# One-core ViT tower: projection weights loaded later under their own semaphore, set-up work reordered, head sums in PSUM

### Which function is being tuned?

```python
# tokens: 196 per image, 768 values each, projected to 192
xp = pad(x, 8)
x_cat = x + xp[:, :, :-16, :-16] + xp[:, :, :-16, 16:] + xp[:, :, 16:, 16:] + xp[:, :, 16:, :-16]
t = patches_of_16x16(x_cat)                              # [64, 196, 768]
t = (t - mean(t)) * rsqrt(var(t) + EPS) * gamma + beta
h = einsum('bnp,dp->bnd', t, W) + b                      # [64, 196, 192]

# attention: 12 heads of 16, q and k normed in each head
qkv = layernorm(h) @ qkv_weight.T
q, k, v = split_heads(qkv)
attn = softmax(norm(q) * 16 ** -0.5 @ norm(k).T)
h = h + merge_heads(attn @ v) @ proj_weight.T

# experts: one of three for each image, by its mean token
y = layernorm(h)
scores = softmax(mean(y, axis=1) @ Wg.T)
e = argmax(scores)
out = h + scores[e] * (gelu(y @ W1[e] + b1[e]) @ W2[e] + b2[e])
```

### What was edited?

- SP issues 24 small loads of the projection weights and the load of the gate weights one step later, behind the load of image 1, and they count on a new semaphore, `later_weights_in`.
- TensorE sums the q, k and v weights directly after the patch weights' columns, and the product with beta comes behind them.
- VectorE centres the patch weights ahead of its blanks (memsets). The sums over each head of the q and k weights (`qkv_gs`) lie in PSUM bank `Z` where they lay in SBUF.
- The split of the projection weights and the fixed rows of `x2` move from the set-up into VectorE's steps, behind the token statistics of image 1 and of image 2.
- Waits follow: TensorE begins its steps once the patch weights are centred, and waits for the bias and the later weights where they are used.

```diff
--- before.py
+++ after.py
@@ -182,7 +182,6 @@
         beta_cols = take(128, CB, T)
         tok_b = take(T, D)
         qkv_raw = take(128, 2, 3 * D)
-        qkv_gs = take(128, 2, 2 * HEADS)
         proj_raw = take(128, 3, D)
 
 
@@ -224,6 +223,7 @@
         a_den = W[:, 384:384 + 3 * BLOCKS].rearrange("p (g b) -> p g b", g=3)
         attn = W[:, 0:3 * BLOCKS * HD].rearrange("p (g b e) -> p g b e", g=3, e=HD)
 
+        qkv_gs = Z[:, 0:4 * HEADS].rearrange("p (k g) -> p k g", k=2)
         qk_var = YZ[0:T, :, 2 * D:2 * D + 2 * HEADS]
         qk_t = YZ[0:T, :, 2 * D + 2 * HEADS:2 * D + 4 * HEADS]
 
@@ -235,6 +235,8 @@
 
         tok_in = sem("tok_in")
         weights_in = sem("weights_in")
+        later_weights_in = sem("later_weights_in")
+        weights_high = sem("weights_high")
         const_ready = sem("const_ready")
         blanks_ready = sem("blanks_ready")
         setup_dve = sem("setup_dve")
@@ -323,7 +325,7 @@
         block = ctx.enter_context(nc.Block())
 
         CONSTS = 5
-        WEIGHTS = 6 + 2 * HEADS
+        WEIGHTS, LATER_WEIGHTS = 5, 2 * HEADS + 1
         BLANKS = 8
         LEAD_IN, LAG = 6, 2
         assert B % 4 == 0
@@ -407,17 +409,20 @@
                 sp.dma_start(qkv_raw[KC:LEAD, 0], qkvW[0:LEAD - KC, 1]).then_inc(weights_in, 16)
                 for rows in (slice(0, TAIL), slice(TAIL, 2 * TAIL)):
                     sp.dma_start(qkv_raw[rows, 1], qkvW[LEAD - KC:KC, 1]).then_inc(weights_in, 16)
+
+            def load_later_weights():
+
                 for h in range(HEADS):
                     g, q = divmod(h, 4)
                     k, at = divmod(h * HD, KC)
                     for half in range(2):
                         sp.dma_start(proj_raw[32 * q + HD * half:32 * q + HD * (half + 1), g],
-                                     projW[at:at + HD, k]).then_inc(weights_in, 16)
-                sp.dma_start(gate_w, gateW).then_inc(weights_in, 16)
+                                     projW[at:at + HD, k]).then_inc(later_weights_in, 16)
+                sp.dma_start(gate_w, gateW).then_inc(later_weights_in, 16)
 
             def begin_experts():
 
-                sp.wait_ge(weights_ready, 1)
+                sp.wait_ge(weights_ready, 2)
                 sp.dma_start(b1_raw[B1_HIGH:B1_LOW + 1], b1.partition_broadcast(B1_LOW + 1 - B1_HIGH)).then_inc(experts_in, 16)
                 sp.dma_start(b2_all, b2.rearrange("e d -> (e d)").partition_broadcast(T)).then_inc(experts_in, 16)
                 load_expert(0)
@@ -430,6 +435,8 @@
                 load_x(im, 6)
                 if im.stands_at(-LEAD_IN):
                     load_weights()
+                if im.stands_at(1 - LEAD_IN):
+                    load_later_weights()
                 if im.stands_at(0):
                     begin_experts()
                 save_y2(im, -2)
@@ -800,6 +807,11 @@
                                         tok_gam.unsqueeze(2).to_broadcast([128, CB, D]), ALU.mult))
             self_step(dve.tensor_copy(beta_cols, tok_bet.unsqueeze(2).to_broadcast([128, CB, T])))
 
+            dve.wait_ge(setup_mm, 1)
+            self_step(dve.scalar_tensor_tensor(
+                tok_full[:, :, 0:D], X[:, 0:D].unsqueeze(1).to_broadcast([128, CB, D]), -1.0 / PD,
+                tok_full[:, :, 0:D], ALU.mult, ALU.add))
+
             for s in range(2):
                 dve.memset(val[s], 0.0).then_inc(blanks_ready, 1)
             for blank in (q_st, k_st):
@@ -810,20 +822,14 @@
             for s in range(2):
                 dve.memset(O[s][:, G:BLOCKS * 32], 1.0).then_inc(blanks_ready, 1)
 
-
-            for s in range(4):
-                dve.memset(x2[s][TAIL:128, 1, 1], 0.0).then_inc(rows_set, 1)
-            dve.wait_ge(rows_set, 4)
-            for s in range(4):
-                for row in (B1_HIGH, B1_LOW):
-                    dve.memset(x2[s][row:row + 1, 1, 1], S_ACT).then_inc(rows_set, 1)
-
-            dve.wait_ge(setup_mm, 1)
-            self_step(dve.scalar_tensor_tensor(
-                tok_full[:, :, 0:D], X[:, 0:D].unsqueeze(1).to_broadcast([128, CB, D]), -1.0 / PD,
-                tok_full[:, :, 0:D], ALU.mult, ALU.add))
-            dve.wait_ge(weights_in, WEIGHTS * 16)
-            dve.tensor_tensor(tok_bias, Y[0:T, 0:D], tok_b, ALU.add).then_inc(patch_weights_ready, 1)
+            def set_rows():
+
+                for s in range(4):
+                    dve.memset(x2[s][TAIL:128, 1, 1], 0.0).then_inc(rows_set, 1)
+                dve.wait_ge(rows_set, 4)
+                for s in range(4):
+                    for row in (B1_HIGH, B1_LOW):
+                        dve.memset(x2[s][row:row + 1, 1, 1], S_ACT).then_inc(rows_set, 1)
 
             def expert_low(e):
 
@@ -859,11 +865,18 @@
                         qkv_gs[:, k].unsqueeze(2).to_broadcast([128, 2 * HEADS, HD]), -1.0 / HD,
                         qkv_raw[:, k, 0:2 * D].rearrange("p (g e) -> p g e", e=HD), ALU.mult, ALU.add))
                 self_step(dve.tensor_scalar(qkv_w[:, 0], qkv_raw, S_W, None, ALU.mult))
+                dve.wait_ge(setup_mm, 3)
+                dve.tensor_tensor(tok_bias, Y[0:T, 0:D], tok_b, ALU.add).then_inc(patch_weights_ready, 1)
                 dve.tensor_scalar(qkv_w[0:TAIL, 1, 1], qkv_raw[0:TAIL, 1], S_W, None, ALU.mult)
                 dve.scalar_tensor_tensor(qkv_w[:, 1, 0], qkv_raw[:, 0], S_W, qkv_w[:, 0, 0], ALU.mult, ALU.subtract)
                 dve.scalar_tensor_tensor(qkv_w[TAIL:128, 1, 1], qkv_raw[TAIL:128, 1], S_W, qkv_w[TAIL:128, 0, 1],
-                                         ALU.mult, ALU.subtract)
-                self_step(dve.tensor_scalar(proj_w[:, 0], proj_raw, S_W, None, ALU.mult))
+                                         ALU.mult, ALU.subtract).then_inc(weights_ready, 1)
+
+            def prepare_projection():
+
+                dve.wait_ge(later_weights_in, LATER_WEIGHTS * 16)
+                dve.tensor_scalar(proj_w[:, 0], proj_raw, S_W, None, ALU.mult).then_inc(weights_high, 1)
+                dve.wait_ge(weights_high, 1)
                 dve.scalar_tensor_tensor(proj_w[:, 1], proj_raw, S_W, proj_w[:, 0], ALU.mult,
                                          ALU.subtract).then_inc(weights_ready, 1)
 
@@ -908,6 +921,10 @@
             @of_image
             def stats_tokens(im, d):
                 norm_stats(h0[im.slot(d, 4)], h0_ready, bn1, mv1, ln1_stat, im, d)
+                if im.stands_at(1 - d):
+                    prepare_projection()
+                if im.stands_at(2 - d):
+                    set_rows()
 
             def low(psum, dst, scale, high_done, split, im, d):
                 wait(dve, high_done, im.upto(d))
@@ -1075,8 +1092,8 @@
                 norm_qk(im, 2, 1)
                 low_a(im, 0)
 
+            prepare_weights()
             dve.wait_ge(patch_weights_ready, 1)
-            prepare_weights()
             dve.wait_ge(blanks_ready, BLANKS)
             over_images(dve, step)
 
@@ -1200,9 +1217,7 @@
             pe.wait_ge(const_ready, CONSTS)
             pe.wait_ge(setup_dve, 2)
             for c in range(CB):
-                pe.matmul(X[:, 0:D], ones[:, :], tok_full[:, c, 0:D], start=(c == 0), stop=(c == CB - 1))
-            for c in range(CB):
-                last = pe.matmul(Y[0:T, 0:D], beta_cols[:, c], tok_raw[:, c], start=(c == 0), stop=(c == CB - 1))
+                last = pe.matmul(X[:, 0:D], ones[:, :], tok_full[:, c, 0:D], start=(c == 0), stop=(c == CB - 1))
             last.then_inc(setup_mm, 1)
             pe.wait_ge(weights_in, WEIGHTS * 16)
             for sums, cols in ((W, slice(0, 2 * D)), (S[0], slice(2 * D, 3 * D))):
@@ -1211,6 +1226,10 @@
                                      start=(k == 0), stop=(k == 1))
             last.then_inc(setup_mm, 1)
 
+            for c in range(CB):
+                last = pe.matmul(Y[0:T, 0:D], beta_cols[:, c], tok_raw[:, c], start=(c == 0), stop=(c == CB - 1))
+            last.then_inc(setup_mm, 1)
+
             @of_image
             def patches_mm(im, d, j):
                 s = im.slot(d, 4)
@@ -1253,6 +1272,7 @@
             def queries_keys_mm(im, d, j):
                 if im.stands_at(-d):
                     pe.wait_ge(weights_ready, 1)
+                    pe.wait_ge(patch_weights_ready, 1)
                 wait(pe, yT_split, im.upto(d))
 
                 wait(pe, (k_ready, q_ready)[j][1], im.upto(d - 1))
@@ -1324,6 +1344,8 @@
 
             @of_image
             def project_mm(im, d):
+                if im.stands_at(-d):
+                    pe.wait_ge(weights_ready, 2)
                 wait(pe, aT_ready, im.upto(d))
 
                 wait(pe, y2T_split, im.upto(d - 1))
@@ -1347,7 +1369,7 @@
                                             ident[0:T, 0:T])
                 last.then_inc(y2T_ready, 1)
 
-            pe.wait_ge(patch_weights_ready, 1)
+            pe.wait_ge(setup_dve, 3)
 
             def step(im):
                 weigh(im, -1, 2)
@@ -1377,6 +1399,8 @@
             pe.wait_ge(y2T_high, B)
             pe.wait_ge(h1_ready, B)
```

(2 more changed lines are left out.)

### Where does the old version spend its time?

The page is one execution under the profiler, slowest core; times in us unless marked ns, Lnnn a source line. Parts: engine busy times, 40 slices in busy tenths (PEclk is TensorE's granted clock), DMA queues, the critical chain, the costliest instruction groups (busy, mean ns, idle before and its releaser), DMA issues.

```text
span 1427.3 us, 44446 instructions
## 1 busy us (share of the span) xinstructions
PE 1331.3 (93%) x14888; PEld 1117.1 (78%) x14888; DVE 1163.3 (82%) x3393; ACT 1033.9 (72%) x2377; POOL 843.9 (59%) x914
## 2 busy tenths in 40 slices
PE   4799999999999999999999999998639999999998
PEld 3577777777777777777777777776439999999998
DVE  5688888888888888888888888887747777777776
ACT  1588888888888888888888888886625555555554
POOL 5788888888888888888888888884100000000000
PEclk8899999999999999999999999998659999999999
DMA  5243323323323324233233233231112233333332
GB/s 173 89 132 103 132 92 111 120 92 121 109 92 128 102 92 138 93 97 134 92 106 125 92 118 112 93 105 59 60 51 72 80 91 82 89 85 85 88 85 76
DMA packets 76575, 142.66 MB, mean 100 GB/s; under 512 B 10887, under 2 KB 59241, under 8 KB 76491
## 3 DMA queue, kind: packets, MB, share of 16 engines
q1 hardware_dynamic: 76524, 142.02, 31.7%
HBM read 109.86 MB, written 32.11 MB: 99 GB/s over the span
## 4 chain that ended last, share of the span: by engine, by line
PE 61%; DVE 20%; issue 8%; ACT 7%; POOL 2%; SPq 1%; DMA 0%; DVEq 0%; ACTq 0%; POOLq 0%
PE bank L1195 19%; PE bank L1415 13%; PE bank L1282 6%; PE bank L1333 5%; PE bank L1321 5%; PE bank L1221 5%; PE bank L1299 4%; ACT arena L654 4%; PE bank L1244 3%; DVE arena L874 2%; DVE bank L954 2%; DVE bank L922 2%; DVE bank L992 2%; ACT arena L641 2%; PE bank L1346 2%
## 5 line engine op out<-in xcount | busy, mean ns | idle before, releaser
L1195 PE MATMUL bank<-arena 128*128 128x196 f16 (+3 forms) x3200 | 379.0, 266 | 6.7 <-DMA arena<-y_scratch 3.6
L687 ACT ACTIVATE arena<-bank 98x392 f32<-98x392 f32 x768 | 341.5, 503 | 48.8 <-PE bank L1299 48.3
L1195 PEld LDWEIGHTS bank<-arena 128*128 128x128 f16 (+2 forms) x3200 | 297.2, 109 | 37.5 <-issue 5.3
L1221 PE MATMUL bank<-arena 128*98 128x193 f32 x1536 | 283.8, 334 | 5.9 <-ACT arena L668 4.6
L1221 PEld LDWEIGHTS bank<-arena 128*98 128x98 f32 x1536 | 243.8, 166 | 26.0 <-issue 15.3
L1415 PE MATMUL bank<-arena 128*98 128x192 f16 x2304 | 221.0, 246 | 0.0
L1415 PEld LDWEIGHTS bank<-arena 128*98 128x98 f16 x2304 | 198.7, 124 | 0.0
L524 POOL TENSOR_TENSOR arena<-arena 128x1260 f32<-128x1260 f32 x64 | 182.8, 2856 | 10.1 <-DMA arena<-in_own 10.0
L775 ACT ACTIVATE arena<-arena 128x392 f16<-128x392 f32 x192 | 101.8, 530 | 104.0 <-PE bank L1415 103.9
L543 POOL TENSOR_TENSOR arena<-arena 128x1176 f32<-128x1176 f32 x64 | 171.6, 2682 | 0.4
L1321 PE MATMUL bank<-arena 98*32 98x196 f32 x3072 | 158.1, 339 | 2.5 <-issue 2.5
(11 more groups left out here) (119 smaller groups left out, 2229.7 us busy)
## 6 DMA issues: line engine op xcount, KB each, us to landing
arena<-in_opposite SPq DMA_DIRECT2D x64, 675.0 KB, 4.1
arena<-in_own SPq DMA_DIRECT2D x64, 588.0 KB, 5.4
h_scratch<-arena SPq DMA_DIRECT2D x64, 147.0 KB
arena<-h_scratch SPq DMA_DIRECT2D x64, 147.0 KB
out<-arena SPq DMA_DIRECT2D x64, 147.0 KB
y_scratch<-arena SPq DMA_DIRECT2D x128, 49.0 KB, 4.5
y_scratch<-arena SPq DMA_DIRECT2D x64, 98.0 KB, 4.2
arena<-y_scratch SPq DMA_DIRECT2D x64, 98.0 KB, 2.5
```

The costliest lines, as they stand in the source:

```text
L687: last = act.activation(prob[h], S[h % 2][0:T, 0:2 * G], ACT.Exp, scale=HD ** 0.5 / (S_QK * S_QK))
L1195: last = pe.matmul(dst, left(x_half, w_half, chunk, slice(0, rows)), right(x_half, w_half, chunk, slice(0, rows)), start=(n == 0), stop=(n ...
L1221: last = pe.matmul(X[0:T, j * (D + 1):(j + 1) * (D + 1)], xcat[s][:, c, j * T:(j + 1) * T], tok_full[:, c], start=(c == 0), stop=(c == CB ...
```

### How long did it take before?

| | before |
|---|---|
| time, median of 3 | 1426.79 us (1425.64 to 1429.83) |
| profiled execution, its own time | 1429.13 us |
| its span in the profile | 1427.3 us |
| TensorE busy | 1331.3 us, 93% |
| VectorE busy | 1163.3 us, 82% |
| ScalarE busy | 1033.9 us, 72% |
| GpSimd busy | 843.9 us, 59% |

### What happened to the run time?

Run time stayed within half a per cent, down by 0.26%.

| | before | after |
|---|---|---|
| time, median of 12 | 1429.71 us (1425.64 to 1431.90) | 1425.57 us (1421.45 to 1430.70) |
| ratio of the times | | 0.9974, 95% interval 0.9962 to 0.9987 |
| profiled execution, its own time | 1429.13 us | 1426.43 us |
| its span in the profile | 1427.3 us | 1424.6 us |

The time fell by 0.26%, about 3.7 us by the ratio (the two medians differ by 4.1 us), and the interval allows 1.9 to 5.4 us. The further executions of the kernel before raised its median from 1426.79 to 1429.71 us, so the forecast is best compared as a difference: -3.4 us were forecast and -3.7 us measured. The changed kernel's median, 1425.57 us, lies in the range that was stated.

A forecast was written before the change was run, and what follows sets the result against it. Once VectorE finishes earlier, GpSimd's own adds were taken as the limit, capping the gain at 4.94 us. The terms -4.9 + 1.4 + 0.1 = -3.4 us gave 1423.4 us, with a range from 1420.6 to 1427.2 us.

The forecast's parts named there:

- the sum: Whole kernel: -4.9 us from the set-up, +1.4 us fixed rows, +0.1 us projection split, giving -3.4 us.
- a shift at the start travels to the end: Pipeline: a shift of the first image travels whole through some 60 steps with TensorE busy over nine tenths of the time.
- the set-up chain would start some 5 us earlier and be shorter: Set-up: q, k, v weight sums start 5 us or more earlier; projection split leaves; 4.69 us of head-mean subtractions may fall.
- VectorE would be done well ahead of 32.2 us: Set-up: VectorE's statistics of image 0 come before GpSimd ends image 1's sums at 32.2 us, so GpSimd's adds limit.
- cap the gain at 4.94 us: Start of image 0: the gain cannot exceed GpSimd's 4.94 us idle time, however much the set-up chain shrinks.
- the way to the other side: Start: image 1's load delays GpSimd's first add some 4 us, moved pieces (4.1 us) delay fully; about 1430 us; slower: 0.07.
- the fixed rows of x2, moved into the step of image 2, give 1.4 us back: Step of image 2: 2.9 us of rows meet about 1.5 us of VectorE gaps, delaying image 3's statistics about 1.4 us.
- the projection split falls into a gap and costs 0.1 us: VectorE, behind the statistics of image 1: the moved split falls into a gap and costs perhaps 0.1 us.

### Why was the prediction right in its sum, and which of its steps missed?

**The main cause.** The time fell by 0.26% (3.7 us; the interval allows 1.9 to 5.4 us), and the main cause is that TensorE no longer waits for 25 small loads that it does not need before it sums the q, k and v weights. These sums began at 13.18 us and not at 19.79 us, and GpSimd began `root_tokens` of image 0, which waits for VectorE's statistics, 5.47 us earlier. How much earlier `root_tokens` of an image begins than in the first trace of the kernel before is called its lead. With that split of the wait alone put into the kernel before, the time fell by 0.22% (ratio 0.9978, 0.9965 to 0.9991) and the first lead was 3.56 us. With it taken out of the changed kernel and all else kept, the first lead fell from 5.5 to 2.0 us, and image 4 came 0.9 us later than in the kernel before. The traces of both kernels agree on the cause. The time of the second does not show it: it was still 0.9979 of the kernel before (0.9964 to 0.9995).

**How near the number came.** A gain of 3.4 us was forecast and 3.7 us was measured. The nearness is in part luck. The first lead was 0.5 us larger than its forecast, a fall of TensorE's clock that the sum did not have took more than 1 us, the lead that was left at image 4 was 1.99 and 2.46 us in the two traces of the changed kernel, and the interval of the times is 3.5 us wide.

**That a shift at the start travels to the end: right.** The lead is 1.99 us at image 4 and 2.33 us at image 60.

**That the set-up chain would start some 5 us earlier and be shorter: right in the start, half right in the length.** It started 6.6 us earlier. The two subtractions of head means fell from 4.69 to 1.15 us with their operand in PSUM. The four splits behind them rose from 2.71 to 8.32 us, since they now ran beside GpSimd's adds. One of them shows it best: 128x1152 elements took 0.76 us beside an idle GpSimd and 2.46 us beside a busy one. For the subtractions PSUM is one way out and an idle GpSimd another: with both operands in SBUF they too took 1.15 us in the kernel with the split wait alone, where no add ran beside them. With the head sums put back in SBUF the first lead was 5.56 us and not lower, in an execution in which TensorE's sums took 2.79 us and not 5.09 us.

**That VectorE would be done well ahead of 32.2 us, so that GpSimd's adds, which had ended at that time before, cap the gain at 4.94 us: this step missed.** VectorE was done at 31.61 us. GpSimd still stood idle for 1.27 us until its statistics arrived, and the gain at that point, 5.47 us, was over the cap. Two terms were left out. Image 0's load landed earlier, so that GpSimd began at 9.60 us and not at 12.27 us, which lifts the cap; with the loads in the old order it began at 10.81 us, and the first lead was 4.38 us. And GpSimd and VectorE slowed each other, which used up most of what the cap gave. Over the nine traces GpSimd began between 8.78 and 9.69 us in the new order of the loads (five traces) and between 10.81 and 12.27 us in the old one (four traces), so the order does it, with a spread within each. The adds were the limit in another way than forecast: VectorE's last split had begun at 27.91 us beside GpSimd's last add and ended 0.61 us after it, at 31.03 us, and the statistics followed. The last add ended at 30.42 us and not at 32.22 us, so the gain is 4.94 + 1.80 - 1.27 = 5.47 us. The two omissions nearly cancelled: 4.94 us stood in the sum and 5.47 us was measured.

**That the way to the other side would be image 1's load, which could delay GpSimd's first add by some 4 us: it did not come.** That load was issued at 6.20 us and not at 18.48 us, and GpSimd's first add began 2.67 us earlier and not later.

**That the fixed rows of x2, moved into the step of image 2, give 1.4 us back: right.** The changed kernel loses 1.31 us between image 2 and image 4. With the rows set in the 4.4 us gap of the set-up, in which VectorE waits for the first column sums, it loses nothing there, and the time was 1421.95 us (ratio 0.9954, 0.9933 to 0.9976), with an earlier load and a better clock also in it.

**That the projection split falls into a gap and costs 0.1 us: nearly.** Its first half took 2.39 us beside GpSimd's add and not 0.46 us, so that its own length was misjudged, and the two halves filled the gap. In the three variants of the changed kernel in which TensorE's clock did not fall there, 0.2 us of lead went from image 1 to image 2, so it cost about that at most.

**A term that the sum did not have: TensorE's clock in the first images.** In both traces of the changed kernel the granted clock fell to the lower of its two levels, 1.2 GHz, for part of the stretch from 50 to 55 us (0.68 and 0.66 on average), and the product of image 1 took 2.90 and 3.11 us. In the variant with the fixed rows in the gap the clock held at 2.4 GHz and the same product took 1.80 us. The lines, first of the changed kernel and then of that variant, from TensorE's timelines:

```profile
51.30 2.90 PE L1212 MATMUL bank<-arena 128*98 128x384 f16 x10 [0.92 <-DVE arena L932]
54.61 1.31 PE L1212 MATMUL bank<-arena 128*98 128x192 f16 x10
```

```profile
50.05 1.80 PE L1211 MATMUL bank<-arena 128*98 128x384 f16 x10 [0.92 <-DVE arena L931]
52.08 1.03 PE L1211 MATMUL bank<-arena 128*98 128x192 f16 x10
```

That is 1.10 and 0.28 us more, on the path. Another 0.77 us went between image 0 and image 1. At image 0 20 products took 5.01 us and not 4.25 us as in the kernel before, but that is not all of it: in three other traces in which they took 5.01 us (the second of the kernel before, the split wait alone, the fixed rows in the gap) 0.35 us of lead went. The other 0.42 us stands in VectorE's wait for TensorE's column sums of image 1, 0.67 us where it is 0.25 us with the fixed rows in the gap, and why it was longer stays open. So the sum of the one trace is 5.47 - 0.77 (image 0 to 1: clock 0.35, open 0.42) - 1.40 (clock at image 1, with the projection split) - 1.31 (fixed rows) = 1.99 us.

**What stays open.** The lead in the first pass is 2.0 and 2.5 us in the two traces of the changed kernel, and the timed difference is 3.7 us. The interval reaches down to 1.9 us, so the two do not contradict each other, but the 1.2 to 1.7 us between them are not placed. The stretch from image 60 to the first Gelu of the second pass runs the same code in all kernels and took from 119.75 to 124.17 us in the nine traces, 123.43 and 122.34 us in the two of the kernel before, with the clock moving between its two levels; that scatter is as large as the effect. The changed kernel with the wait put back was 0.9 us behind at image 4 in its trace, and yet its time was 0.9979 of the kernel before (0.9964 to 0.9995). The mean granted clock of each execution goes some way to place that: within a kernel the executions with a higher one were shorter, and this variant had 0.973 on average (10 executions) where the kernel before beside it had 0.968 (27 executions). A straight line common to these 37 executions gives 4.7 us for 0.01 of clock, which leaves 0.7 us, plus or minus 1.5 us, of the 2.6 us between the medians. With the split wait alone the two clocks were equal (0.971 and 0.971), and by the same working 2.6 us, plus or minus 0.9 us, of 2.9 us are left. Both are estimates made after the fact, and whether the variant's higher clock is chance or comes from the edit is not shown. Whether the clock's fall at image 1 comes in most executions of the changed kernel was not settled: both of its traces have it, three of four variants of it do not.

### What carries over to other kernels?

A semaphore that counts many loads makes every user wait for the last one; a count for those that the first user needs is a change of a few lines, and here it gave 0.22% alone where the whole change gave 0.26%. Before work is moved out of a set-up, look for the gap in the set-up that would take it: 2.9 us of memsets fitted a 4.4 us wait at no cost, and cost 1.3 us in a pipeline step with some 1.5 us of gaps. When one engine's chain is moved in time, its operations must be priced again beside what the neighbouring engine does then, not by their durations where they stood.

### What did the runs show of the hardware?

A VectorE operation on SBUF can take several times as long while GpSimd works in SBUF: 0.76 us became 2.46 us (128x1152, f32 to f16, a constant factor), 0.45 us became 2.00 us, and 0.46 us became 2.39 us; GpSimd's add of 2.66 us became 3.42 us. Two subtractions with their second tensor in PSUM took 1.15 us beside a GpSimd add; with both in SBUF they took 4.69 us beside such adds. The lines with the operand in PSUM are those of the variant with the fixed rows in the gap, in which the add runs over all of the subtractions:

```profile
20.63 2.84 POOL L531 TENSOR_TENSOR arena<-arena 128x1260 f32<-128x1260 f32 x1
21.02 1.15 DVE L864 SCALAR_TENSOR_TENSOR arena<-bank,arena 128x384 f32<-128x384 f32 x2
```

The Trainium skill, page "SBUF — State Buffer", section "SBUF: two separate sides", says that VectorE and GpSimd share one pair of ports under an exclusive lock, which a VectorE operation takes with two SBUF inputs or in a two-port mode, and that the loser waits for the whole instruction. The trace agrees: GpSimd's add ran from 21.45 to 24.30 us, and the operation of 2.46 us that had begun at 22.46 us ended 0.62 us after it, about its own 0.76 us behind the add's end. It also agrees the other way round: the add that took 3.42 us and not 2.66 us began at 27.00 us, while VectorE ended one split and ran the next, of 0.74 us.

TensorE's granted clock differs between executions of one kernel in the first 75 us: at 65 to 70 us it was 1.00 in one trace of the changed kernel and 0.71 in the other. It is not told by the busy time just before: from 45 to 50 us TensorE was busy for 3.37 us in the changed kernel, before the fall, and for 3.37 us in the variant with the later loads ahead of image 1's, where the clock held. The Trainium skill, page "TensorE: Matmul & The Clock Gate", section "What's actually happening", says that the number of matmuls at the lower clock varies from run to run of one kernel; these traces agree.
